# Exponentials of the last attention unit in pairs: 1024 columns over two neighbouring PSUM banks

## The chip, the cores and the metric

The kernel runs on one core of a Trainium2 chip. The metric is the device time of one execution in microseconds (us). Engines are named as in the profile: PE is TensorE (matmuls), PEld its weight loads, ACT ScalarE, DVE VectorE, POOL GpSimd, SP the engine that issues most DMAs. PSUM, where PE writes its results, has 8 banks of 512 f32 columns (`ps[:, 0..7, :]`).

## The reference, cut to what matters

```python
q = (x @ Wq).reshape(B, T, N_HEAD, HEAD_DIM).transpose(0, 2, 1, 3)     # B=2, T=1024, 16 heads of 16
k = (x @ Wk).reshape(B, T, N_HEAD_KV, HEAD_DIM).transpose(0, 2, 1, 3)  # 4 groups of k and v
...
att = jnp.einsum('bhqd,bhkd->bhqk', q, k) * scale + alibi + causal
att = jax.nn.softmax(att, axis=-1)
y = jnp.einsum('bhqk,bhkd->bhqd', att, v) ... @ Wo
x = layernorm(x + y)
x = layernorm(x + shared_ffn(x) + top1_routed_ffn(x))                   # 8 experts
```

The change lies in the softmax's exponentials of one eighth of the attention.

## The kernel before, in words

The attention is cut into 8 units, one for each batch and group of k and v (NU = 8; u = 0 to 7). A unit has 36 tiles of scores, each of 128 keys by 512 (4 heads of 128 queries), in 9 groups of 4 (GROUPS = 9, s = 0 to 8; p = 0 to 3). The row maximum of each query is found beforehand ("max tiles", `max_tile`, DVE reductions) and subtracted inside the score matmul.

For each tile PE makes the scores (`score`, line 547), ACT takes the exponential out of PSUM into SBUF (`weights`, line 817, 512 columns), and for each group PE multiplies the four tiles of weights with v (`weigh`, line 558, four matmuls of 32 rows in four strips of the array, which add up in PSUM banks 2 and 3). POOL masks the group's first tile (`mask_probs`, line 1150). In this text S0 to S3 are a group's four scores and W its weighing: S2(5) is the third score of group 5, W(5) that group's weighing.

The order on PE is written out by a table of letters (`ORDER`): a group's turn is S0, S1, S2 of the group, then W of the group **before**, then S3. In units 0 to 6 max tiles of later units stand between these. In unit 7, the last, there is no later unit, and PE's row is only S0(s) S1(s) S2(s) W(s-1) S3(s), for s = 1 to 8, and W(8) at the end. Group 0 of unit 7 is scored in unit 6's last turn.

Scores use three banks in turn, 4, 5 and 6: a score waits (on `s_exp`) for the exponential of the tile three before it. W waits for all four exponentials of its group and for the mask. ACT waits for each score (`s_st`) and, at a group's first tile, for the weighing three groups before (`s_pv`). ACT also copies the sums of banks 2 and 3 out of PSUM (`yU`, lines 826 and 831). After unit 7 the first matmul of the next stage (`spread`, line 620) waits for the last of these copies.

```python
LONG, SHORT = "SMSMSMWMSM", "SMSMSMWMS"
ORDER = (SHORT, LONG) * 4 + (SHORT,)
```

Of the kernel before, what the change touches and what calls it, by code (L numbers as in the profile page):

```python
# [8 lines left out]
ACT = mybir.ActivationFunctionType  # L9
# [7 lines left out]
NU = B * NG  # L17
# [18 lines left out]
SCALE = float(D) ** -0.5  # L36
# [31 lines left out]
def prob_group(s):  # L68

    tiles = []  # L70
    for j in range(4):
        if s <= j:
            tiles.append((j, 0, j, s, s == 0, s == j))
        else:
            qi, i, at = NQ - 1 - j, s - j - 1, NQ - 2 - 2 * j
            kb = i if i < at else qi if i == at else i - 1
            tiles.append((j, 1, qi, kb, i == 0, s == GROUPS - 1))
    return sorted(tiles, key=lambda tile: tile[2] != tile[3])
# [18 lines left out]
GROUPS = 9  # L97
SB = 3
# [6 lines left out]
def max_index(u, t, last=False):  # L105

    if t == NA - 1:
        return u * NA + NA - 1 if last else (u + 1) * NA + LEAD - 1
    if isinstance(u, int) and u == 0:
        return t  # L110
    return u * NA + (t - 1 if t < LEAD else t)
# [10 lines left out]
def layer(nc, x_d, xT_d, wq_d, wk_d, wv_d, wo_d, rt_d, gu_d, dn_d, sg_d, su_d, sd_d, cf_d, cb_d, al_d, one_d, zero_d, thq_d, thk_d,  # L122
          out_d):
    with ExitStack() as ctx:
        def sb(name, shape, dt=F32):
            return ctx.enter_context(nc.sbuf_tensor(name, shape, dt))

        def sem(name):
            return ctx.enter_context(nc.semaphore(name))
# [10 lines left out]
        ps = ctx.enter_context(nc.psum_tensor("ps", [P, 8, 512], F32))  # L140
# [14 lines left out]
        probs = sb("probs", [P, 3 * 4, 512])  # L155
# [92 lines left out]
        s_st, s_exp, s_mask, s_pv, s_yev = (sem(n) for n in ("s_st", "s_exp", "s_mask", "s_pv", "s_yev"))  # L248
# [21 lines left out]
        def qk_count(v):  # L270

            return 32 * (v % STEP < 2) + S_QK * (v // STEP + (v % STEP == 2))

        def a_bank(u, t):

            if u == 0 and t < NA - 1:
                return t % 3
            return (0, 1, 7)[max_index(u, t, u == NU - 1) % 3]
# [210 lines left out]
        def _(pe):  # L489
# [26 lines left out]
            def max_tile(u, k, t):  # L516

                bank = a_bank(u, t)
                i = max_index(u, t, u == NU - 1)
                if i >= 3:  # L520
                    pe.wait_ge(s_amax, i - 2)
                if t == NA - 1:
                    pe.wait_ge(s_mparts, u + 1)
                    pe.transpose(ps[0:3 * HG * NQ, bank, 0:P // 2].bitcast(BF16),
                                 mparts[:, :, :].rearrange("p a b -> p (a b)"), id16).then_inc(s_aps, 1)
                    return
                qi, h0, nh, k0, w, _ = A_TILES[t]
                diag = qi * P - k0
                for i in range(nh):
                    q = Q6[k][0:KROWS, h0 + i, qi * P:(qi + 1) * P]  # L530
                    o = ps[:, bank, i * w:(i + 1) * w]
                    masked = diag < w
                    mm = pe.matmul(o, q, K6[k][0:KROWS, k0:k0 + w], start=True, stop=not masked)  # L533
                    if masked:
                        mm = pe.matmul(o[:, diag:diag + P], id16, mask_qk, start=False, stop=True)  # L535
                mm.then_inc(s_aps, 1)

            def score(u, s, p):

                k, i = u % STEP, u * (4 * GROUPS) + 4 * s + p  # L540
                _, _, qi, kb, _, _ = prob_group(s)[p]
                if s == 0 and p == 0:
                    pe.wait_ge(s_mrow, u * 48 + 48)
                    pe.wait_ge(s_vs, u + 1)
                pe.wait_ge(s_exp, i + 1)
                o = ps[:, 4 + i % SB, :]
                pe.matmul(o, K6[k][0:KROWS, kb * P:(kb + 1) * P], Q6[k][0:KROWS, :, qi * P:(qi + 1) * P],  # L547
                          start=True, stop=True).then_inc(s_st, 1)

            def weigh(u, s):  # L550

                pe.wait_ge(s_exp, u * (4 * GROUPS) + 4 * s + 4 + SB)
                if s <= 1:
                    pe.wait_ge(s_yev, u * 2 + s + 1)
                if s < GROUPS - 1:
                    pe.wait_ge(s_mask, u * (GROUPS - 1) + s + 1)
                for p, (j, bank, _, kb, begins, ends) in enumerate(prob_group(s)):
                    mm = pe.matmul(ps[32 * j:32 * j + VP, 2 + bank, :], Vs[:, u % STEP, kb, :],  # L558
                                   probs[:, 4 * (s % 3) + p, :], start=begins, stop=ends, skip_group_check=True)
                mm.then_inc(s_pv, 1)  # L560
# [13 lines left out]
            def step(u):  # L574
                todo = max_stream(u + 1)[AHEAD:] if u + 1 < NU else []
                if u + 2 < NU:
                    todo += max_stream(u + 2)[:AHEAD]
                for s in range(1, GROUPS + 1):
                    at = 0
                    for c in ORDER[s - 1]:  # L580
                        if c == "M":
                            some(todo, 1)
                        elif c == "W":
                            weigh(u, s - 1)
                        elif s < GROUPS or u + 1 < NU:
                            score(u + s // GROUPS, s % GROUPS, at)
                            at += 1
                assert not todo
# [20 lines left out]
            for p in range(4):  # L609
                score(0, 0, p)  # L610
# [165 lines left out]
        def _(act):  # L776
# [12 lines left out]
            for n in range(NJ):  # L789
# [18 lines left out]
                if n >= ACT_CASTS:  # L808
                    act.wait_ge(s_pr, n + 1)
                    act.activation(parts0[n][0:m, 1, :], rest0[n % 3][0:m, :], ACT.Copy).then_inc(s_pm, 1)  # L810

            def weights(u, s):
                for p in range(4):
                    act.wait_ge(s_st, u * (4 * GROUPS) + 4 * s + p + 1)
                    if p == 0:
                        act.wait_ge(s_pv, u * GROUPS + s + 1)
                    act.activation(probs[:, 4 * (s % 3) + p, :], ps[:, 4 + (4 * s + p) % SB, :], ACT.Exp, scale=SCALE  # L817
                                   ).then_inc(s_exp, 1)

            def step(u, last=False):  # L820
                for s in range(1, GROUPS):
                    weights(u, s)
                    if s == 4:
                        act.wait_ge(s_pv, u * GROUPS + 4 + 3)
                        act.wait_ge(s_yst[0], u * 16 + 16)
                        act.activation(yU[:, 0, :], ps[:, 2, :], ACT.Copy).then_inc(s_yev, 1)
                if not last:
                    weights(u + 1, 0)
                act.wait_ge(s_pv, u * GROUPS + GROUPS + 3)
                act.wait_ge(s_yst[1], u * 16 + 16)  # L830
                act.activation(yU[:, 1, :], ps[:, 3, :], ACT.Copy).then_inc(s_yev, 1)

            weights(0, 0)
            for u in range(NU):
                step(u, last=u == NU - 1)
# [48 lines left out]
        def _(dve):  # L884
            def reduce_tile(u, t):
                qi, h0, nh, k0, w, second = A_TILES[t]
                dve.wait_ge(s_aps, max_index(u, t) + 1)
                o = mx1[:, h0:h0 + nh, qi - 4] if second else mx0[:, h0:h0 + nh, qi]
                dve.tensor_reduce(o, ps[:, a_bank(u, t), 0:nh * w].rearrange("p (h w) -> p h w", h=nh), AX.X,  # L889
                                  ALU.max).then_inc(s_amax, 1)  # L890
# [44 lines left out]
            def turned_max(u):  # L935

                dve.wait_ge(s_aps, max_index(u, NA - 1, u == NU - 1) + 1)
                if u > 0:
                    dve.wait_ge(s_mrow, u * 48)
                dve.tensor_copy(mrow[:], ps[0:3 * HG * NQ, a_bank(u, NA - 1), 0:P // 2].bitcast(BF16)  # L940
                                ).then_inc(s_amax, 1)
# [165 lines left out]
        def _(pool):  # L1107
# [6 lines left out]
            for n in range(NJ):  # L1114
                m = P if JOBS[n][1] < 2 else NG * D
                pool.wait_ge(s_pm, n + 1)
                _, middle, low = Q_AT if JOBS[n][1] < 2 else K_AT
                if n < DIRECT:
                    lo, md = wide[n][0:m, low, :], wide[n][0:m, middle[0], :]
                else:  # L1120
                    lo, md = parts0[n][0:m, 2, :], parts0[n][0:m, 1, :]
                pool.tensor_tensor(lo, rest0[n % 3][0:m, :], md, ALU.subtract).then_inc(s_pl, 1)
# [154 lines left out]
```

## Time and profile before

| | |
|---|---|
| three runs | 563.21, 566.37 and 566.53 us; median 566.37 |
| profiled execution | 566.02 us, its span 564.3 us |
| mean granted PE clock | 0.963 of full speed |
| PE busy | 517.8 us (92% of the span) |
| ACT busy | 229.3 us (41%) |
| W(0) to W(8) of unit 7 | start at 261.79 and 280.74 us |

Start times are from the first instruction of the span. Matmul records end a little after the next one starts, since they are pipelined: distances are taken from start to start. A row of the timeline merges neighbours of one line ("x3"), and the bracket behind it is the engine's idle time before it and what ended it.

### The profile page before, as it was taken

The numbers are of one execution on the slowest core, as the hardware profiler recorded it, in microseconds if no ns is written. First come the engines' busy times: TensorE is split into PE (matmuls) and PEld (weight loads), VectorE is DVE, ScalarE is ACT, GpSimd is POOL, SyncE is SP. The second block draws the span as 40 slices with busy tenths as digits, with TensorE's granted clock in tenths as the row PEclk, the third lists the DMA queues.
The fourth block names the chain that finished last, engine by engine and source line by source line (L and its number), as shares of the span: only waits on it lengthen the run. The fifth ranks groups of instructions, "written<-read, shape, count | busy, mean of one in ns | idle before, by whom it ended". The sixth has DMA issues, their size and how long they took to land.

```text
span 564.3 us, 7465 instructions
## 1 busy us (share of the span) xinstructions
PE 517.8 (92%) x2538; PEld 258.7 (46%) x2538; DVE 299.3 (53%) x624; ACT 229.3 (41%) x465; POOL 172.4 (31%) x240
## 2 busy tenths in 40 slices
PE   5987999996999999998879899989989999999991
PEld 1432333332333434332156755554665666656561
DVE  1789879795788888880065642212222333323332
ACT  3441667673767676768800131101012222222310
POOL 4331212131121212132100108740003454554543
PEclk9999999998999999999976989999999999999997
DMA  7762406367181717071327300321112222222220
GB/s 222 132 191 72 74 22 190 72 177 213 45 208 55 213 51 213 22 227 37 99 68 227 113 0 1 112 75 38 56 56 67 65 65 76 59 77 63 63 51 28
DMA packets 39460, 54.92 MB, mean 97 GB/s; under 512 B 5887, under 2 KB 27971, under 8 KB 39316
## 3 DMA queue, kind: packets, MB, share of 16 engines
q1 hardware_dynamic: 33472, 34.90, 23.2%
q0 software_dynamic: 5952, 19.56, 11.2%
q8 instruction: 21, 0.34, 0.3%
q14 instruction: 15, 0.12, 0.1%
HBM read 34.76 MB, written 17.52 MB: 93 GB/s over the span
## 4 chain that ended last, share of the span: by engine, by line
PE 77%; DVE 8%; DMA 4%; ACT 4%; SPq 3%; issue 2%; another core or an unknown queue 1%; POOL 1%; POOLq 0%; ACTq 0%; DVEq 0%
PE ps L738 14%; PE ps L658 10%; PE ps L558 10%; PE ps L533 9%; PE ps L547 8%; PE ps L757 7%; DVE mx L889 6%; PE ps L669 5%; DMA qk_or_dn<-kparts 4%; PE ps L503 4%; PE ps L630 3%; PE ps L749 2%; ACT probs L817 2%; PE ps L535 2%; PE ps L647 1%
## 5 line engine op out<-in xcount | busy, mean ns | idle before, releaser
L889 DVE TENSOR_REDUCE mx<-ps 128x1 f32<-128x512 f32 (+4 forms) x312 | 183.2, 643 | 35.3 <-PE ps L535 27.2
L817 ACT ACTIVATE probs<-ps 128x512 f32<-128x512 f32 x288 | 151.3, 606 | 75.3 <-PE ps L547 75.1
L533 PE MATMUL ps<-qk_or_dn 127*128 127x512 bf16 (+3 forms) x384 | 118.3, 334 | 10.6 <-DMA qk_or_dn<-kparts 5.4
L547 PE MATMUL ps<-qk_or_dn 127*128 127x512 bf16 x288 | 101.3, 383 | 2.9 <-ACT probs L817 2.6
L1150 POOL TENSOR_SCALAR_AFFINE_SELECT probs<-probs 128x512 f32<-128x512 f32 x64 | 40.6, 634 | 176.6 <-ACT probs L817 176.6
L738 PE MATMUL ps<-wgu,tmp 128*128 x184 | 82.9, 593 | 0.1
L558 PE MATMUL ps<-probs,Vs 128*32 128x512 f32 x576 | 77.0, 607 | 0.7 <-ACT probs L817 0.7
L533 PEld LDWEIGHTS ps<-qk_or_dn 127*128 127x128 bf16 x384 | 37.4, 98 | 85.4 <-DVE mx L889 63.3
L535 PE MATMUL ps<-cb 128*128 128x128 bf16 x256 | 51.4, 225 | 0.0
L1194 POOL DMA_INDIRECT rows<-acc,tok x23 | 22.7, 986 | 91.2 <-DMA acc<-x_all 46.7
L1078 DVE TENSOR_TENSOR tmp<-tmp,ps 128x512 f32<-128x512 f32 x23 | 15.8, 687 | 65.0 <-PE ps L738 65.0
L738 PEld LDWEIGHTS ps<-wgu,tmp 128*128 128x128 f32 x184 | 33.2, 190 | 33.4 <-issue 33.3
L547 PEld LDWEIGHTS ps<-qk_or_dn 127*128 127x128 bf16 x288 | 27.2, 99 | 42.1 <-ACT probs L817 23.6
L757 PE MATMUL ps<-qk_or_dn,tmp 128*128 x184 | 43.6, 380 | 0.8 <-ACT tmp L870 0.8
L870 ACT ACTIVATE tmp<-ps 128x512 f32<-128x512 f32 x23 | 13.7, 597 | 74.9 <-PE ps L749 74.9
L757 PEld LDWEIGHTS ps<-qk_or_dn,tmp 128*128 128x128 f32 x184 | 34.9, 190 | 15.1 <-issue 11.5
L847 ACT ACTIVATE tmp<-ps 128x512 f32<-128x512 f32 x16 | 9.4, 597 | 66.7 <-PE ps L658 63.9
L535 PEld LDWEIGHTS ps<-cb 128*128 128x128 bf16 x256 | 25.5, 100 | 14.6 <-issue 2.2
L669 PE MATMUL ps<-wsd,tmp 128*128 128x256 f32 x128 | 29.8, 391 | 2.4 <-DVE x_all L1066 2.4
L658 PE MATMUL ps<-probs,wsg 128*128 128x512 f32 x64 | 31.5, 615 | 0.0
L658 PE MATMUL ps<-probs,wsu 128*128 128x512 f32 x64 | 31.2, 611 | 0.0
L503 PE MATMUL ps<-probs,yU 128*128 128x512 f32 x48 | 24.5, 648 | 6.1 <-DMA yU<-in_wq 6.1
(115 smaller groups left out, 466.7 us busy)
## 6 DMA issues: line engine op xcount, KB each, us to landing
wgu<-in_gu POOLq DMA_DIRECT2D x8, 1024.0 KB, 7.0
qk_or_dn<-qparts SPq DMA_DIRECT2D x36, 128.0 KB
yT<-yU SPq DMA_DIRECT2D x16, 256.0 KB, 2.4
qk_or_dn<-in_dn SPq DMA_DIRECT2D x8, 512.0 KB, 8.1
tmp<-xs SPq DMA_DIRECT2D x23, 128.5 KB
qparts<-wgu SPq DMA_DIRECT2D x6, 384.0 KB, 3.2
tmp<-yT SPq DMA_DIRECT2D x34, 64.0 KB
xs<-rows POOLq DMA_DIRECT2D x1, 2056.0 KB, 10.0
```

The source lines that it names most:

```text
L503: mm = pe.matmul(ps[:, 4 + n % 4, :], w, xTc[:, c, kc, :], start=kc == 0, stop=kc == KC - 1)
L533: mm = pe.matmul(o, q, K6[k][0:KROWS, k0:k0 + w], start=True, stop=not masked)
L535: mm = pe.matmul(o[:, diag:diag + P], id16, mask_qk, start=False, stop=True)
L547: pe.matmul(o, K6[k][0:KROWS, kb * P:(kb + 1) * P], Q6[k][0:KROWS, :, qi * P:(qi + 1) * P], start=True, stop=True).then_inc(s_st, 1)
L558: mm = pe.matmul(ps[32 * j:32 * j + VP, 2 + bank, :], Vs[:, u % STEP, kb, :], probs[:, 4 * (s % 3) + p, :], start=begins, stop=ends, skip_ ...
L658: mm = pe.matmul(ps[:, bank + 2 * (n % 2), :], w[:, kc, f * P:(f + 1) * P], x1T[:, kc, c * CH:(c + 1) * CH], start=kc == 0, stop=kc == KC - 1)
L669: mm = pe.matmul(ps[:, 4 + n % 2, 0:H], hidden_part(c, f)[:, t * P:(t + 1) * P], wsd[:, f, :], start=f == 0, stop=f == FC - 1)
L738: mm = pe.matmul(ps[:, 2 * k + half_i, :], xsT[k][:, kc, :], wgu[:, bass.ds(e * (KC * 2 * I) + (kc * 2 * I + half_i * I), I)], start=kc == ...
L757: mm = pe.matmul(ps[:, 7, 0:H], ehT[j % 2][:, f, :], wdn[:, bass.ds(experts[j] * (FC * H) + f * H, H)], start=f == 0, stop=f == FC - 1)
L817: act.activation(probs[:, 4 * (s % 3) + p, :], ps[:, 4 + (4 * s + p) % SB, :], ACT.Exp, scale=SCALE).then_inc(s_exp, 1)
L889: dve.tensor_reduce(o, ps[:, a_bank(u, t), 0:nh * w].rearrange("p (h w) -> p h w", h=nh), AX.X, ALU.max).then_inc(s_amax, 1)
L1150: pool.affine_select(tile, tile, [[0, HG], [1, P]], ALU.is_ge, zero, base=0, channel_multiplier=-1).then_inc(s_mask, 1)
```

## The change

In unit 7, groups 1 to 8, the four exponentials of a group become two, each of 1024 columns over two neighbouring banks. Pairs of banks are used in turn: (6, 7), (0, 1), (4, 5), and so on, so six banks instead of three hold scores; banks 0, 1 and 7 held max tiles before. A pair's exponential waits for both of its scores, and raises `s_exp` by 2. A pair's first score waits until the exponential of the pair three before it is done (`pair_free`), the first two pairs until group 0's four exponentials are done; the second score of a pair waits for nothing. All else, the order of PE's matmuls among it, stands as it was.

```diff
+        def pair_bank(s, p):
+
+            return (0, 4, 6)[(4 * s + p) // 2 % 3]
+
+        def pair_free(s, p):
+
+            return (NU - 1) * 4 * GROUPS + max(4, 4 * s + p // 2 * 2 - 4)
...
-                pe.wait_ge(s_exp, i + 1)
-                o = ps[:, 4 + i % SB, :]
+                if u == NU - 1 and s >= 1:
+                    if p % 2 == 0:
+                        pe.wait_ge(s_exp, SB + pair_free(s, p))
+                    o = ps[:, pair_bank(s, p) + p % 2, :]
+                else:
+                    pe.wait_ge(s_exp, i + 1)
+                    o = ps[:, 4 + i % SB, :]
...
+            def weight_pairs(u, s):
+                for p in (0, 2):
+                    act.wait_ge(s_st, u * (4 * GROUPS) + 4 * s + p + 2)
+                    if p == 0:
+                        act.wait_ge(s_pv, u * GROUPS + s + 1)
+                    b = pair_bank(s, p)
+                    act.activation(probs[:, 4 * (s % 3) + p:4 * (s % 3) + p + 2, :], ps[:, b:b + 2, :], ACT.Exp,
+                                   scale=SCALE).then_inc(s_exp, 2)
+
             def weights(u, s):
+                if u == NU - 1 and s >= 1:
+                    weight_pairs(u, s)
+                    return
```

ACT at the start of unit 7, before: behind unit 6's last copy (L831) come four exponentials to a group, the first of which also waits for the weighing three groups back.

```order
L831 ACTIVATE yU<-ps 128x512 [waits s_yst1,s_pv]
L817 ACTIVATE probs<-ps 128x512 [waits s_pv,s_st]
L817 ACTIVATE probs<-ps 128x512 [waits s_st] x3
L817 ACTIVATE probs<-ps 128x512 [waits s_pv,s_st]
L817 ACTIVATE probs<-ps 128x512 [waits s_st] x3
```

The same place on ACT now (L831 is now the pair's line, L856 the copy's).

```order
L856 ACTIVATE yU<-ps 128x512 [waits s_yst1,s_pv]
L831 ACTIVATE probs<-ps 128x1024 [waits s_pv,s_st]
L831 ACTIVATE probs<-ps 128x1024 [waits s_st]
L831 ACTIVATE probs<-ps 128x1024 [waits s_pv,s_st]
L831 ACTIVATE probs<-ps 128x1024 [waits s_st]
```

Two instructions stand where four stood. PE in the last unit, before, from W(0) to W(2): the four scores between two weighings are S3 of one group and S0, S1, S2 of the next, and each waits for an exponential.

```order
L558 MATMUL ps<-probs,Vs 32x512 [waits s_mask,s_yev,s_exp]
L558 MATMUL ps<-probs,Vs 32x512 x3
L547 MATMUL ps<-qk_or_dn 128x512 [waits s_exp] x4
L558 MATMUL ps<-probs,Vs 32x512 [waits s_mask,s_yev,s_exp]
L558 MATMUL ps<-probs,Vs 32x512 x3
L547 MATMUL ps<-qk_or_dn 128x512 [waits s_exp] x4
L558 MATMUL ps<-probs,Vs 32x512 [waits s_mask,s_exp]
```

The same place on PE now (L560 is the score, L571 the weighing).

```order
L571 MATMUL ps<-probs,Vs 32x512 [waits s_mask,s_yev,s_exp]
L571 MATMUL ps<-probs,Vs 32x512 x3
L560 MATMUL ps<-qk_or_dn 128x512
L560 MATMUL ps<-qk_or_dn 128x512 [waits s_exp]
L560 MATMUL ps<-qk_or_dn 128x512
L560 MATMUL ps<-qk_or_dn 128x512 [waits s_exp]
L571 MATMUL ps<-probs,Vs 32x512 [waits s_mask,s_yev,s_exp]
```

No matmul moved: S3, a pair's second score, is still the first one behind the weighing; only its wait is gone, as that of S1.

## Rows read from the trace of the kernel before

**Rows 1.** The page: busy time by engine, and the granted clock in 40 slices.

```profile
PE 517.8 (92%) x2538; PEld 258.7 (46%) x2538; DVE 299.3 (53%) x624; ACT 229.3 (41%) x465; POOL 172.4 (31%) x240
PEclk9999999998999999999976989999999999999997
```

**Rows 2.** Waits, 254 to 283 us: total us, times, longest us.

```profile
PEld ps L547 <- ACT probs L817: 17.5, 24, 0.8
ACT probs L817 <- PE ps L547: 5.0, 10, 2.0
```

**Rows 3.** The chain that ended last, in order of time: start us, us, what.

```profile
275.30 0.61 ACT probs L817
275.95 0.39 PE ps L547
276.34 0.99 PE ps L558 x8
277.34 0.34 PE ps L547
277.70 0.61 ACT probs L817
...
281.81 0.76 issue
```

**Rows 4.** Timeline of PE, the last unit: start, length, idle before.

```profile
260.39 0.82 PE L547 MATMUL ps<-qk_or_dn 127*128 127x512 bf16 x3
261.47 0.39 PE L547 MATMUL ps<-qk_or_dn 127*128 127x512 bf16 x1 [0.26 <-ACT probs L817]
261.79 1.07 PE L558 MATMUL ps<-probs,Vs 128*32 128x512 f32 x8
262.79 1.52 PE L547 MATMUL ps<-qk_or_dn 127*128 127x512 bf16 x4
264.24 1.06 PE L558 MATMUL ps<-probs,Vs 128*32 128x512 f32 x8
...
278.67 1.07 PE L558 MATMUL ps<-probs,Vs 128*32 128x512 f32 x8
279.67 0.39 PE L547 MATMUL ps<-qk_or_dn 127*128 127x512 bf16 x1
280.74 1.07 PE L558 MATMUL ps<-probs,Vs 128*32 128x512 f32 x8 [0.69 <-ACT probs L817]
282.57 3.22 PE L620 MATMUL ps<-tmp,cf 16*128 16x512 f32 x4 [0.76 <-issue]
```

**Rows 5.** Timeline of ACT, the last unit.

```profile
260.82 0.60 ACT L817 ACTIVATE probs<-ps 128x512 f32<-128x512 f32 x1 [0.33 <-PE ps L547]
261.31 0.59 ACT L831 ACTIVATE yU<-ps 128x512 f32<-128x512 f32 x1
...
277.70 2.06 ACT L817 ACTIVATE probs<-ps 128x512 f32<-128x512 f32 x4 [0.33 <-PE ps L547]
280.09 0.60 ACT L817 ACTIVATE probs<-ps 128x512 f32<-128x512 f32 x1 [0.33 <-PE ps L547]
281.88 0.60 ACT L831 ACTIVATE yU<-ps 128x512 f32<-128x512 f32 x1 [1.19 <-PE ps L558]
```

**Rows 6.** Groups of ACT by form: busy us, mean ns of one.

```profile
L797 ACT ACTIVATE wgu<-wgu 128x1024 bf16<-128x1024 bf16 x2 | 2.1, 1057 | 0.1
L810 ACT ACTIVATE wgu<-tmp 128x512 bf16<-128x512 f32 x4 | 2.5, 630 | 10.2 <-DVE tmp L900 10.2
```

**Rows 7.** Timeline of POOL: the last mask of the unit.

```profile
276.45 0.63 POOL L1150 TENSOR_SCALAR_AFFINE_SELECT probs<-probs 128x512 f32<-128x512 f32 x1 [1.76 <-ACT probs L817]
```

**Rows 8.** Windows: length, busy by engine, granted clock, DMA share, GB/s.

```profile
252.00:254.00 2.00, 0.85 (x4) 0.29 (x4) 1.08 (x6) 0.37 (x1) 0.00 (x0) 1.00 0.98 314
282.00:284.00 2.00, 1.43 (x3) 0.69 (x4) 0.00 (x0) 0.47 (x1) 0.00 (x0) 0.78 0.35 118
284.00:286.00 2.00, 2.00 (x4) 0.50 (x3) 1.39 (x2) 0.00 (x0) 0.00 (x0) 0.50 0.06 16
320.00:322.00 2.00, 1.26 (x12) 1.20 (x11) 0.53 (x6) 0.75 (x2) 1.26 (x2) 1.00 0.00 0
```

## The prediction

> **What bounds the kernel now.** I read the page's busy times first: PE is busy 92% of the span and ACT 41% [rows 1]. That is a mean over stages; the change lies only in the last attention unit, so the question is what bounds those 20 us, from W(0) at 261.79 us to W(8) at 280.74 us [rows 4]. There both engines wait for one another: PE's weight loads for scores sat idle 17.5 us until an exponential was done, in 24 waits, and ACT 5.0 us until a score was, in 10 [rows 2]. Neither alone is the limit; a loop through both is. The chain of waits shows it [rows 3]: an exponential (p3 of a group; starts 275.30), then S2 of the next group, which waits for the bank that it frees (275.95), W (276.34), S3 behind W (277.34), and S3's exponential (277.70). One turn is 277.70 - 275.30 = 2.40 us. ACT is busy 2.06 us of it, four exponentials in a row, and idle 0.33 us [rows 5].
>
> The unit's end is on the path of the whole kernel. The last copy of sums starts at 281.88, as W(8) ends [rows 5], and the next stage's first matmul follows at 282.57 with 0.76 us idle, which is that copy [rows 3, 4]. So a shift of W(8) passes whole to the end, unless PE's clock later takes or gives something.
>
> **The steps in numbers, from rows.** From the last turn, where nothing else stands between [rows 4, 5]: W to the S3 behind it 279.67 - 278.67 = 1.00 us; S3 to the start of its exponential 280.09 - 279.67 = 0.42; exponential to the W that waits for it 280.74 - 280.09 = 0.65, of which the exponential is 0.60 and the signal 0.05. Scores behind one another are (0.82 - 0.39) / 2 = 0.215 apart, and S2 to W is 261.79 - 261.47 = 0.32 [rows 4].
>
> **What an exponential of 1024 columns takes** the trace of before does not show. The nearest rows are copies on ACT: 1057 ns for 1024 columns and 630 ns for 512 [rows 6], so 427 ns for 512 more columns; 0.60 + 0.43 = 1.02 us (rounded from 597 + 427 ns). That is the value I take, since it is the same engine and the same 512 additional columns. The ends: four exponentials in a row start (2.06 - 0.60) / 3 = 0.487 us apart [rows 5]; two whole such steps are 0.97 us, and 0.60 + 0.487 = 1.08 us is two separate exponentials one behind the other. The Trainium skill (ScalarE: Activation LUTs, What ACT_TABLE_LOAD costs) gives 186 ns + 0.833 ns a column for an ACTIVATE with immediate scale and bias, so an estimate of 1.04 us for 1024 columns, by which the sum below would be 1.5 in place of 1.4 us; for 512 columns it gives 0.61, near the 0.60 of the trace.
>
> **The loop after the change.** The gain is on ACT: a pair keeps it for some 1.02 - 0.11 = 0.91 us instead of 0.97, where 0.11 = 0.60 - 0.487 is the overlap of neighbours. That is 0.06 us for each of 16 pairs. But PE's order did not move: S3 still stands behind W of the group before. The second exponential of a group holds p2 and p3, so it now waits for S3, while before p2's exponential ran beside W. And W of the group waits for that second exponential. The new loop is: second pair 1.02 + signal 0.05, W 1.00, S3 to ACT 0.42, second pair of the next group. Sum 2.49 us, against 2.40.
>
> What lies beside it: the first pair of the next group starts when ACT is free, 0.91 us into the loop, and is out of the way at 1.82, before the second pair can start at 2.49. S0, S1 and S2 of the next group run while the second pair runs: S2 starts 3 x 0.215 = 0.65 us after S3, W could follow at 0.97, and must wait until 0.42 + 1.07 = 1.49, so PE idles there. Their banks were freed a group earlier, so the three pairs of banks cost nothing, and gain nothing: what held S2 was a bank, what holds W now is the data. The mask takes 0.63 us [rows 7] behind the first pair: 1.93 + 0.05 + 0.63 = 2.61 us into the loop, while W is due at 2.49 + 1.07 = 3.56; hidden by nearly 1 us. The copy of sums after group 4 adds 0.487 on ACT: the first pair of group 5 is then out of the way at 2.31, still before 2.49, so it costs nothing; a pair 0.09 us longer would use up that cover.
>
> **The sum.** Start: S0(1) and S1(1) stood right behind S3(0) at 260.39 [rows 4]. Now S0(1) needs all four exponentials of group 0. The last starts at 260.82 [rows 5], so S0(1) starts at 261.47, as S2(1) does before; S2(1) 0.43 later, W(0) at 261.90 + 0.32 = 262.22 instead of 261.79. S3(1)'s pair starts at 262.22 + 1.42 = 263.64, and W(1) at 263.64 + 1.07 = 264.71 instead of 264.24: **+0.47**. Before, W(1) to W(8) took 280.74 - 264.24 = 16.50 us (the last turn, 2.07, is short, since no further S0 to S2 stands in it). Now there are 7 turns of 2.49 = 17.43: **+0.93**. Together **+1.40 us**. With the ends of the pair's time, 0.97 and 1.08, 8 second pairs are on the path: -0.4 and +0.5, so +1.0 to +1.9. Nothing after the unit is changed; DMA and the next stage start from the same copy and shift with it.
>
> The profiled execution took 566.02 us (span 564.3), so it would be 567.4. The median of the runs, 566.37, is 0.35 higher, so 567.8 by that. I give 567.5.
>
> **Rivals.**
>
> *ACT sets the pace.* If the unit were bound by ACT's busy time alone, 16 pairs would give back 16 x 0.06 = 1.0 us: 565.0. For it: ACT is busy 2.06 of 2.40 us. Against: it already idles 0.33 us in each turn for S3, and the order keeps S3 there. 5%.
>
> *Slower by more than 1%: PE's clock falls inside the unit.* PE's idle time comes in one piece of 1.49 - 1.04 = 0.45 us before each W (S2 ends 0.65 + 0.39 = 1.04 us after S3 starts). If the lower level (0.50 of full speed, 1.2 GHz) were granted, W and S3 would take up to 1.42 us more in each turn: 10 us over 7 turns, 577; it decides beyond 1% from 4 slow turns (5.7 + 1.4), 573. For it: the clock fell to 0.78 and then 0.50 right behind this unit, in 282 to 286 us, where a wait of 0.76 and matmuls on 16 rows stand [rows 4, 8]. Against: it stayed at 1.00 with PE busy 0.85 of 2.00 us, and 1.26 of 2.00 [rows 8], both less than the 82% (2.04 of 2.49) here. The Trainium skill (TensorE: Matmul & The Clock Gate, A second HAM failure mode: psum-queue depth-cycling) says that short idle times of PE between groups of matmuls, from going round PSUM banks, can make the clock swing between its levels; the windows above don't bear it out so far. 6%.
>
> *The clock behind the unit falls at another place.* PE ran at 0.50 just after the unit [rows 8], and the three runs of one program lie 3.3 us apart (563.21 to 566.53). A stage that starts 1.4 us later may meet the low level at other instructions: 564 to 571, and in the extreme 3% below 560.7. 21%, that 3% within it.
>
> *The pair is worth nothing* (runs as two of 512): +1.9, so 567.9; within the forecast's ends.
>
> **How the numbers follow.** The forecast has 68%. 1% is 5.7 us, about what a measurement of this kernel can tell from no change. The forecast, the first rival, the last and most of the third lie within it: 0.90. Slower by more: 0.07 (6% and 1% of the third). Faster: 0.03. The range takes the forecast's ends and most of the spread of the runs on both sides: 563.5 to 570.5.
>
> **What would show it.** In the changed profile: second pairs of about 1.02 us; turns from W to W of 2.49 us; ACT idle some 0.6 us before each second pair (2.49 - 0.91 - 1.02 = 0.56), ended by a score; PE idle about 0.45 before each W, ended by an exponential; W(8) some 1.4 us later against the unit's start; clock 1.00 throughout the unit. It would be wrong if a second pair started before S3's end would allow, if a pair took under 0.93 us (then the turn is below 2.40), or if the granted clock in the unit is below 1.00.

## The result and the profile after

The changed kernel takes 567.2 us in the median of its runs, the kernel before 564.17 us over 20 runs on the same chips. The ratio is 1.0049 (95% interval 1.0029 to 1.0069): slower by 2.8 us (0.5%), somewhere between 1.6 and 3.9. One of the changed kernel's 20 runs (574.51 us) fell in a slower state and is left out of the ratio, so the ratio gives a little less than the medians do. The three runs that were known beforehand had a median of 566.37, which was high for this kernel. That the forecast's 567.5 lies so near 567.2 is in part luck for that reason, and the fair comparison is of the differences: +1.4 us forecast (+1.0 to +1.9), +2.8 (1.6 to 3.9) measured.

The profiled execution of the changed kernel took 565.71 us (span 564.0), no longer than that of before (566.02). So the unit has to be read by itself. Timeline of PE in its last unit, in the columns of [rows 4]; L560 is a score, L571 a weighing, L633 the next stage's first matmul:

```profile
261.81 0.82 PE L560 MATMUL ps<-qk_or_dn 127*128 127x512 bf16 x3 [0.69 <-ACT probs L842]
262.56 1.06 PE L571 MATMUL ps<-probs,Vs 128*32 128x512 f32 x8
...
265.12 1.06 PE L571 MATMUL ps<-probs,Vs 128*32 128x512 f32 x8 [0.53 <-ACT probs L831]
266.12 1.04 PE L560 MATMUL ps<-qk_or_dn 127*128 127x512 bf16 x4
267.68 1.06 PE L571 MATMUL ps<-probs,Vs 128*32 128x512 f32 x8 [0.53 <-ACT probs L831]
...
272.80 1.06 PE L571 MATMUL ps<-probs,Vs 128*32 128x512 f32 x8 [0.53 <-ACT probs L831]
...
275.37 1.06 PE L571 MATMUL ps<-probs,Vs 128*32 128x512 f32 x8 [0.53 <-ACT probs L831]
...
283.05 1.06 PE L571 MATMUL ps<-probs,Vs 128*32 128x512 f32 x8 [1.17 <-ACT probs L831]
284.88 2.56 PE L633 MATMUL ps<-tmp,cf 16*128 16x512 f32 x4 [0.76 <-issue]
```

The bracket is what is new: PE now idles 0.53 us before each weighing from W(1) on (1.17 before W(8)), and an exponential ends it. From W to W it is 267.68 - 265.12 = 2.56 us, against 2.40 before. The unit's time is counted from the start of group 0's last exponential (261.16 here, 260.82 in [rows 5]). From it to W(8) it is 283.05 - 261.16 = 21.89 us, against 280.74 - 260.82 = 19.92: **+1.97 us**.

ACT in the same stretch, and the group of the pairs (L842 is a single exponential, L831 a pair, L851 the copy of sums):

```profile
261.16 0.60 ACT L842 ACTIVATE probs<-ps 128x512 f32<-128x512 f32 x1 [0.33 <-PE ps L560]
...
266.61 1.94 ACT L831 ACTIVATE probs<-ps 128x1024 f32<-128x1024 f32 x2 [0.62 <-PE ps L560]
...
272.65 0.59 ACT L851 ACTIVATE yU<-ps 128x512 f32<-128x512 f32 x1
273.13 3.10 ACT L831 ACTIVATE probs<-ps 128x1024 f32<-128x1024 f32 x3
```

```profile
L831 ACT ACTIVATE probs<-ps 128x1024 f32<-128x1024 f32 x16 | 15.7, 1022 | 4.6 <-PE ps L560 4.3 <-issue 0.3
```

A pair takes 1022 ns. ACT is busy less (1.94 us in a turn, in place of 2.06 in [rows 5]) and idle more: 0.62 us, ended by a score, in place of 0.33. Its time was saved where nobody waited for it. The chain of waits shows the loop, in the columns of [rows 3]:

```profile
266.19 0.34 PE ps L560
266.52 0.02 issue
266.54 0.02 ACTq L827
266.56 0.04 issue
266.61 1.03 ACT probs L831
...
267.68 1.06 PE ps L571 x8
268.75 0.34 PE ps L560
```

S3, pair, W, S3: S2 and its bank, which stood in the loop of [rows 3], are gone, and the whole 1.03 us of a pair stands in it instead of a single exponential's 0.61. One piece is new: between S3 and the pair stands ACTq L827, an instruction of ACT's instruction queue. Asked for that line, the trace shows one before the second pair of each of the 8 groups, 17 ns long:

```profile
L827 ACTq EVENT_SEMAPHORE  x8: 17/17/17, 264.0 to 281.9; - x8
```

It is the wait for S3 (`act.wait_ge(s_st, ...)`). The order shown with the change folds it into the pair's own line, but on the chip it is an instruction by itself.

Windows of the changed kernel and of the kernel before, in the columns of [rows 8], show why the two profiled executions end alike. First the unit and the stretch behind it, changed kernel:

```profile
262.00:283.00 21.00, 16.20 (x96) 3.62 (x94) 0.95 (x1) 16.35 (x18) 4.45 (x7) 1.00 0.27 85
283.00:330.00 47.00, 40.29 (x186) 29.26 (x187) 25.93 (x71) 4.94 (x9) 5.10 (x8) 0.89 0.39 122
```

The same two stretches before:

```profile
262.00:283.00 21.00, 17.99 (x102) 3.94 (x95) 0.95 (x1) 17.30 (x34) 4.44 (x7) 1.00 0.27 85
283.00:330.00 47.00, 41.35 (x177) 30.24 (x176) 25.60 (x70) 4.45 (x8) 5.09 (x8) 0.82 0.39 122
```

The granted clock in the unit is 1.00 in both. Behind it, it was 0.89 in this execution and 0.82 in that of before, and from the next stage's first matmul to the end of the span this execution took 564.0 - 284.88 = 279.1 us and that of before 564.3 - 282.57 = 281.7 (in the 47 us from that matmul on, the clock was 0.88 and 0.82). That is one execution each, and it hid the unit's 1.97 us; over the runs it does not.

### The profile page after: what moved, and what is told of

The parts are those of the page before. It is cut to its first block, busy times and chain, and to the rows that moved or that the text cites. A ratio compares the mean times of both kernels' runs of the same rounds, so it can differ in the third digit from the quotient of the medians.

```text
span 564.0 us, 7457 instructions
## 1 busy us (share of the span) xinstructions
PE 513.0 (91%) x2538; PEld 256.7 (46%) x2538; DVE 299.3 (53%) x624; ACT 228.5 (41%) x449; POOL 172.6 (31%) x240
## 4 chain that ended last, share of the span: by engine, by line
PE 77%; DVE 9%; ACT 4%; DMA 3%; issue 2%; SPq 2%; another core or an unknown queue 1%; POOL 1%; POOLq 0%; ACTq 0%; DVEq 0%
PE ps L751 14%; PE ps L571 11%; PE ps L671 10%; PE ps L541 9%; PE ps L560 8%; PE ps L770 7%; DVE mx L914 6%; PE ps L682 4%; PE ps L511 3%; PE ps L643 3%; DMA qk_or_dn<-kparts 2%; PE ps L762 2%; PE ps L543 2%; ACT probs L831 1%; PE ps L660 1%
## 5 line engine op out<-in xcount | busy, mean ns | idle before, releaser
L842 ACT ACTIVATE probs<-ps 128x512 f32<-128x512 f32 x256 | 134.7, 603 | 73.9 <-PE ps L560 73.7
L560 PE MATMUL ps<-qk_or_dn 127*128 127x512 bf16 x288 | 99.5, 382 | 1.8 <-ACT probs L842 1.7
L571 PE MATMUL ps<-probs,Vs 128*32 128x512 f32 x576 | 76.7, 605 | 4.9 <-ACT probs L831 4.9
L560 PEld LDWEIGHTS ps<-qk_or_dn 127*128 127x128 bf16 x288 | 27.1, 99 | 37.8 <-ACT probs L842 11.8
```

## The experiments

**Theory:** the unit is bound by a loop through both engines, not by ACT. Pairing lengthens that loop, since the second pair contains S3, which stands behind W, and the next W needs that pair. **Rivals:** the exponential of two banks, or the late first score, costs; ACT sets the pace; the order of PE alone is at fault. Every run changes the last unit alone. Lengths are from group 0's last exponential to the next stage's first matmul (line 620 or 633); before, 282.57 - 260.82 = 21.75 us [rows 4, 5].

| kernel | turn, us | length, us | against before | ratio in all (95%) |
|---|---|---|---|---|
| before | 2.40 | 21.75 | | |
| changed | 2.56 | 23.72 | +1.97 | 1.0049 (1.0029 to 1.0069) |
| six banks, singles | 2.07 | 20.20 | -1.55 | 0.998 (0.9951 to 1.001) |
| pairs as halves | 2.56 | 23.74 | +1.99 | one run: 566.31 us |
| before, S3 first | 2.40 | 21.90 | +0.15 | 0.9995 (0.997 to 1.002) |
| pairs, S3 first | 1.97 | 19.03 | -2.72 | 0.9943 (0.9919 to 0.9966) |
| six banks, singles, S3 first | 1.97 | 19.26 | -2.49 | 0.9973 (0.9943 to 1.0004) |
| pairs, S3 first, early start | 1.97 | 18.42 | -3.33 | 0.994 (0.9903 to 0.9978) |

**Six banks, single exponentials.** The change without the pairing:

```diff
-                for p in (0, 2):
-                    act.wait_ge(s_st, u * (4 * GROUPS) + 4 * s + p + 2)
+                for p in range(4):
+                    act.wait_ge(s_st, u * (4 * GROUPS) + 4 * s + p + 1)
...
-                    b = pair_bank(s, p)
-                    act.activation(probs[:, 4 * (s % 3) + p:4 * (s % 3) + p + 2, :], ps[:, b:b + 2, :], ACT.Exp,
-                                   scale=SCALE).then_inc(s_exp, 2)
+                    b = pair_bank(s, p) + p % 2
+                    act.activation(probs[:, 4 * (s % 3) + p, :], ps[:, b, :], ACT.Exp,
+                                   scale=SCALE).then_inc(s_exp, 1)
```

> The changed kernel with its six banks and its waits of PE, but four exponentials of 512 columns to a group again, each waiting for its own score. My theory (the loop is second exponential, W, S3 behind W): the exponential on the loop is 0.60 instead of 1.02 us, and its start 0.42 instead of 0.49 behind the score, so a turn from W to W is 0.65 + 1.00 + 0.42 = 2.07 us (2.56 in the changed kernel, 2.40 before), W(0) to W(8) about 16.9 us (20.5 in the changed kernel, 18.95 before), in all some 1.5 us less than before. Rival (pairs of banks or the late first score cost, not the pairing): a turn stays near 2.5 us. Rival (ACT sets the pace): 4 x 0.487 = 1.95 us a turn.

Its PE timeline, and the start of its unit on ACT:

```profile
264.84 1.06 PE L571 MATMUL ps<-probs,Vs 128*32 128x512 f32 x8
...
266.91 1.07 PE L571 MATMUL ps<-probs,Vs 128*32 128x512 f32 x8
...
281.56 2.38 PE L633 MATMUL ps<-tmp,cf 16*128 16x512 f32 x4 [0.76 <-issue]
```

```profile
261.36 0.60 ACT L842 ACTIVATE probs<-ps 128x512 f32<-128x512 f32 x1 [0.33 <-PE ps L560]
...
264.19 6.82 ACT L831 ACTIVATE probs<-ps 128x512 f32<-128x512 f32 x13 [0.17 <-PE ps L560]
```

The turn is 266.91 - 264.84 = 2.07 us, as expected, and the idle time before W is gone, but for 0.41 us in the turn with the copy of sums and 0.69 before W(8); ACT runs 13 exponentials with no gap that breaks the row. So the change holds a gain (its banks: the loop through S2's bank is broken) and a loss that is larger (the pairing, 2.56 - 2.07 = 0.49 us a turn). In all, -1.1 us (-2.8 to +0.6): no more than consistent with -1.5.

**Pairs taken as halves.** Two exponentials of 512 columns in place of each pair, both waiting for the pair's second score:

```diff
-                    act.wait_ge(s_st, u * (4 * GROUPS) + 4 * s + p + 1)
+                    act.wait_ge(s_st, u * (4 * GROUPS) + 4 * s + p // 2 * 2 + 2)
```

(against the run with six banks and singles.)

> The changed kernel, but each pair taken as two exponentials of 512 columns, both waiting for the pair's second score. If the 0.07 us by which a pair starts later behind its score (0.49 instead of 0.42) belongs to the 1024-column instruction: first half 0.42 behind the score, turn 0.42 + 0.487 + 0.65 + 1.00 = 2.56 us. If it belongs to S3, which waits for nothing of its own now: 0.49 and a turn of 2.63 us.

Its PE, one turn, and the chain of waits in it:

```profile
267.28 1.06 PE L571 MATMUL ps<-probs,Vs 128*32 128x512 f32 x8 [0.53 <-ACT probs L831]
268.28 1.04 PE L560 MATMUL ps<-qk_or_dn 127*128 127x512 bf16 x4
269.84 1.06 PE L571 MATMUL ps<-probs,Vs 128*32 128x512 f32 x8 [0.53 <-ACT probs L831]
```

```profile
268.34 0.34 PE ps L560
268.68 0.02 issue
268.70 0.03 ACT probs L831
...
269.20 0.60 ACT probs L831
```

The turn is 269.84 - 267.28 = 2.56 us, that of the changed kernel, with no instruction of 1024 columns in it: the rival that two banks in one instruction are slow falls. It is the wait for the pair that costs, since p2 no longer runs beside W. And a half starts 268.70 - 268.28 = 0.42 us behind S3, so the 0.49 of the changed kernel doesn't belong to S3.

It need not belong to the 1024 columns either, which was the other case of the expectation. Here the first half follows S3 with no wait instruction between, since the half carries its wait itself. In the changed kernel the wait instruction stands where a half would have started, 266.54 - 266.12 = 0.42 us behind S3, and the pair starts 0.07 us after it. That both turns are 2.56 us comes from two differences that cancel: the two halves take 269.20 + 0.60 - 268.70 = 1.10 us, the pair 1.03, and the pair starts 0.07 later.

**S3 ahead of W, in the kernel before.**

```diff
-                    for c in ORDER[s - 1]:
+                    for c in "SSSSW" if u == NU - 1 else ORDER[s - 1]:
```

> The kernel before with the same order S0 S1 S2 S3 W in the last unit, three banks and single exponentials. My theory: S3 then needs the bank of p0 of its own group, so a loop through the bank takes the place of the one through W: turn 2.39 us, as before, and no difference in all (within 0.5 us). Rival (the order alone is what costs): turn 1.97 us, some 2.5 us less in all.

Its PE, one turn:

```profile
264.78 1.06 PE L558 MATMUL ps<-probs,Vs 128*32 128x512 f32 x8
...
266.86 0.39 PE L547 MATMUL ps<-qk_or_dn 127*128 127x512 bf16 x1 [0.26 <-ACT probs L817]
267.18 1.07 PE L558 MATMUL ps<-probs,Vs 128*32 128x512 f32 x8
```

267.18 - 264.78 = 2.40 us, with the same 0.26 us of waiting for an exponential as in [rows 4], now in front of S3: the bank takes over from the order. No gain of the order alone is shown (in all -0.3 us, -1.7 to +1.1), as expected.

**S3 ahead of W, in the changed kernel.** The same line, in the changed kernel.

> The changed kernel with one more edit: in the last unit S3 stands ahead of W of the group before (S0 S1 S2 S3 W). My theory: the second pair no longer waits for W, so the loop is broken; PE itself sets the pace, 3 x 0.215 + 0.32 + 1.00 = 1.97 us a turn; W(0) to W(8) about 15.6 us; in all some 2.7 us less than before (about 0.5%). Rival (a pair over two banks is slow in itself, or the clock behind the unit takes it all): turn above 2.3 us, or no gain in all.

Its PE, and the start and the last pairs on its ACT:

```profile
264.08 1.07 PE L571 MATMUL ps<-probs,Vs 128*32 128x512 f32 x8
...
266.05 1.07 PE L571 MATMUL ps<-probs,Vs 128*32 128x512 f32 x8
...
279.66 1.07 PE L571 MATMUL ps<-probs,Vs 128*32 128x512 f32 x8 [0.65 <-ACT probs L831]
281.49 1.95 PE L633 MATMUL ps<-tmp,cf 16*128 16x512 f32 x4 [0.76 <-issue]
```

```profile
262.46 0.60 ACT L842 ACTIVATE probs<-ps 128x512 f32<-128x512 f32 x1 [0.33 <-PE ps L560]
...
272.00 7.61 ACT L831 ACTIVATE probs<-ps 128x1024 f32<-128x1024 f32 x8
```

266.05 - 264.08 = 1.97 us a turn and no bracket on PE until W(8): PE has become the bound, and ACT runs eight pairs in a row. In all -3.2 us (-4.6 to -1.9): faster than both kernels. The change needed this one line.

**The same order with six banks and single exponentials.** The first run's edit and the order's line together.

> Six banks, four single exponentials to a group, and the order S0 S1 S2 S3 W in the last unit: the run with pairs and this order, without the pairing. My theory: PE sets the pace there (3 x 0.215 + 0.32 + 1.00 = 1.97 us a turn), so pairing is worth nothing in the loop; it shows only in the turn with the copy of sums, where ACT is full (about 2.4 instead of 2.07 us). From the last exponential of group 0 to W(8) 17.4 us against 17.2 with pairs and 19.9 before; in all some 2.5 us less than before. Rival (ACT sets the pace, pairing is what brought the gain): a turn of 2.06 us or more, in all 1 us or more slower than with pairs.

Its PE, and the start of its unit on ACT:

```profile
265.11 1.07 PE L571 MATMUL ps<-probs,Vs 128*32 128x512 f32 x8
...
267.07 1.06 PE L571 MATMUL ps<-probs,Vs 128*32 128x512 f32 x8
...
271.01 1.06 PE L571 MATMUL ps<-probs,Vs 128*32 128x512 f32 x8
...
273.07 1.07 PE L571 MATMUL ps<-probs,Vs 128*32 128x512 f32 x8
...
278.95 1.07 PE L571 MATMUL ps<-probs,Vs 128*32 128x512 f32 x8 [0.88 <-ACT probs L831]
280.78 1.95 PE L633 MATMUL ps<-tmp,cf 16*128 16x512 f32 x4 [0.76 <-issue]
```

```profile
261.52 0.60 ACT L842 ACTIVATE probs<-ps 128x512 f32<-128x512 f32 x1 [0.33 <-PE ps L560]
```

The turn is 1.96 to 1.97 us without any pair. The expectation was wrong in one place: the turn with the copy of sums is 273.07 - 271.01 = 2.06 us, not 2.4. What ACT lost there shows at the end, where W(8) waits 0.88 us for an exponential, 0.65 with pairs. The pairing is worth 19.26 - 19.03 = 0.23 us of the unit's length by these two traces; the times in all, whose intervals overlap, can't tell it.

**An early start.** Pairs and order as above, and the first pair on banks 0 and 1, which no exponential of group 0 uses:

```diff
-            return (0, 4, 6)[(4 * s + p) // 2 % 3]
+            return (6, 4, 0)[(4 * s + p) // 2 % 3]
...
-            return (NU - 1) * 4 * GROUPS + max(4, 4 * s + p // 2 * 2 - 4)
+            return (NU - 1) * 4 * GROUPS + (p // 2 * 3 if s == 1 else 4 * s + p // 2 * 2 - 4)
```

> Pairs with the order S0 S1 S2 S3 W, and the pairs of banks taken in another turn: (0, 1) first, then (6, 7), then (4, 5), so that the first score of group 1 waits for nothing and the third only for group 0's third exponential. It tests the term of the start (0.43 us by which S0(1) and with it W(0) came late). My theory: W(0) starts about 0.76 us behind the start of group 0's last exponential instead of 1.62, from there to W(8) 16.6 us against 17.2 with the late start; in all some 3.3 us less than before (0.6%). Rival (the start is hidden behind ACT's copy of sums): no change against the late start.

Its PE, and the start on its ACT:

```profile
262.04 1.06 PE L571 MATMUL ps<-probs,Vs 128*32 128x512 f32 x8
...
279.70 1.09 PE L633 MATMUL ps<-tmp,cf 16*128 16x512 f32 x2 [0.76 <-issue]
280.95 1.12 PE L633 MATMUL ps<-tmp,cf 16*128 16x512 f32 x2 [0.16 <-DMA tmp<-rden]
```

```profile
261.28 0.60 ACT L842 ACTIVATE probs<-ps 128x512 f32<-128x512 f32 x1 [0.33 <-PE ps L560]
```

W(0) starts 262.04 - 261.28 = 0.76 us behind the last exponential, and the unit is 0.61 us shorter still. A new wait shows: 0.16 us for a DMA into the next stage, which the longer units of the other runs don't show. In all -3.4 us (-5.5 to -1.2), the lowest median of all kernels run (561.42 us), though not separable from the run without the early start.

## Why the prediction was right, and where it was off

**What bounds the unit: right.** The loop through ACT and PE was read off the chain of waits, and each run that cut it at another place moved the turn by the expected amount: 2.07, 2.40, 1.97 us. The 17.5 and 5.0 us of [rows 2] are looser evidence than the prediction makes of them: they run from 254 us, so part of unit 6 is in them, and the 17.5 are idle times of weight loads, while PE's score matmuls waited only 1.5 us for exponentials between W(0) and the end of W(8).

**An exponential of 1024 columns: right.** 1.02 us forecast from copies of 1024 and 512 columns [rows 6], 1022 ns measured. The Trainium skill (ScalarE: Activation LUTs, What ACT_TABLE_LOAD costs) gives an estimate of 1.04 us by its formula; the trace is 2% below.

**The loop after the change: right in kind, 0.07 us short.** The term that was too small is "S3 to ACT 0.42": it was taken from single exponentials, and a pair starts 266.61 - 266.12 = 0.49 us behind its score, since a wait instruction stands between them that a single exponential on the loop did not have. So a turn is 2.56, not 2.49. Eight pairs of the path make 0.56 us of it, and 1.40 + 0.56 = 1.96 is the measured +1.97 us. The bounds of the unknown cost were set on the pair's duration alone; its start was treated as known, and was not.

**What was costed at nothing cost nothing.** The start came as forecast (S0(1) 261.81 - 261.16 = 0.65 us behind the last exponential, W(0) 0.75 behind S0(1)). The mask is nowhere a wait of PE. The turn with the copy of sums is 275.37 - 272.80 = 2.57 us, the same as the others. ACT's row merges three pairs there, yet the second of them still waited for S3 and not for ACT:

```profile
274.23 0.02 ACTq L827
...
274.29 1.03 ACT probs L831
```

The pair before it started at 273.13 and takes 1.02 us, so it was over at 274.15, before that wait was. The cover held, as forecast.

**The rivals.** ACT as the pace: out, since ACT's idle time grew while its work fell. The clock inside the unit: out, it was 1.00 with PE busy 16.20 of 21.00 us. The Trainium skill (TensorE: Matmul & The Clock Gate, A second HAM failure mode: psum-queue depth-cycling) tells of a kernel in which short idle times of PE between groups of matmuls, from going round PSUM banks, made the clock swing between its levels. This trace does not show it: PE idled 0.53 us in every turn, going round three pairs of banks, and the clock stayed at its upper level. The clock behind the unit: it was another one (0.89 against 0.82 in the two profiled executions), and the 2.6 us between them behind the unit are more than the change itself; over the runs no gain or loss from it is shown. The time in all rose by 2.8 us where the unit's rise is 1.97; the interval (1.6 to 3.9) holds it, and whether the other 0.8 us is anything stays open.

## What to carry to other kernels

An instruction that takes two tiles at once waits for the later of them and delivers the earlier of them late; before joining two, see what stands between their producers in the other engine's order, and whether the saved time is on the loop at all. When a stage is bound by loops, ask of each edit which loop is left: here the banks alone were worth -1.55 us of the unit (the loop through W and S3 was left, 2.07 us a turn), the order alone +0.15 (a loop through a bank was left, 2.40), and both together -2.49. A stage of known length is best judged from its own marks in the trace, when the rest of the kernel varies by more than the change.

## What the runs showed of the hardware

An ACTIVATE of 1024 columns over two PSUM banks started 0.49 us behind the start of the score that it waited for, one of 512 columns over one bank 0.42 us, at the same place of the program (the run with halves). Only the first has its wait as an instruction of its own in ACT's queue: the wait comes 0.42 us behind the score, and the ACTIVATE 0.07 us after the wait. So the whole difference lies behind that instruction.

Why the wait stands apart is not shown, but the instruction records narrow it down. The copies of 1024 columns of [rows 6] and the exponentials of 512 raise their semaphore by one and carry their wait themselves. The 16 pairs raise `s_exp` by 2, and none carries its wait. That points at the raise by 2 rather than at the columns; no run has a pair that raises by one. If that is the cause, a pair that raises by one would bring the turn to about 2.56 - 0.07 = 2.49 us, an estimate from these rows, so still above the 2.40 of before.
